# Expert weights gathered as float32 and converted on the way, with the tile list worked off from two places in turn

## What was changed

The 40 converting DMAs and the bfloat16 copies of the expert weights go; the indirect gathers of the expert stage take the float32 weights and convert while they write the buffers. The shared MLP's weights are still converted ahead. The tile list is worked off as 0, 12, 1, 13, 2, ...: buffer 0 has the first half of the list and buffer 1 the second, so tile i-2 is the neighbour of tile i in the list. The order within the GpSimd queue and the waits of the gathers stay.

```diff
+TILE = [i // 2 + (i % 2) * ((NT + 1) // 2) for i in range(NT)]
...
-    wgu_f = [nc.dram_tensor(f"wgu{k}", [E * 128, 2 * NDT * n * 128], F32, kind="ExternalInput").ap()
-             for k, (f0, n) in enumerate(GU_CUT)]
-    wdn_f = [nc.dram_tensor(f"wdn{k}", [E * 128, n * D], F32, kind="ExternalInput").ap()
-             for k, (f0, n) in enumerate(DN_CUT)]
+    wgu = [nc.dram_tensor(f"wgu{k}", [E * 128, 2 * NDT * n * 128], F32, kind="ExternalInput").ap()
+           for k, (f0, n) in enumerate(GU_CUT)]
+    wdn = [nc.dram_tensor(f"wdn{k}", [E * 128, n * D], F32, kind="ExternalInput").ap()
+           for k, (f0, n) in enumerate(DN_CUT)]
...
-    wgu = [nc.dram_tensor(f"wgub{k}", [E * 128, 2 * NDT * n * 128], BF16, kind="Internal").ap()
-           for k, (f0, n) in enumerate(GU_CUT)]
-    wdn = [nc.dram_tensor(f"wdnb{k}", [E * 128, n * D], BF16, kind="Internal").ap()
-           for k, (f0, n) in enumerate(DN_CUT)]
...
-                e.memset(tidx[:, i:i + 1], float(i))
+                e.memset(tidx[:, i:i + 1], float(TILE[i]))
...
-            def cast_expert(x, k):
-
-                i = 5 * x + k
-                e.wait_ge(ex, 256 * (i // 14 + 1) + 13 * (i % 14))
-                rows = slice(128 * x, 128 * (x + 1))
-                if k < len(GU_CUT):
-                    e.dma_start(out=wgu[k][rows], in_=wgu_f[k][rows], max_dma_last_dim=4096).then_inc(ex_cast, 16)
-                else:
-                    k -= len(GU_CUT)
-                    e.dma_start(out=wdn[k][rows], in_=wdn_f[k][rows], max_dma_last_dim=4096).then_inc(ex_cast, 16)
-
-            EX_CASTS = [(x, k) for x in range(E) for k in range(5)]
...
-                casts = EX_CASTS[14 * cc:14 * (cc + 1)]
-                for x, k in casts[:5]:
-                    cast_expert(x, k)
                 scatter(cc)
-                for x, k in casts[5:]:
-                    cast_expert(x, k)
                 add_bo(cc + 1)
...
-            e.wait_ge(ex_cast, 16 * len(EX_CASTS))
...
-                e.dma_start(out=ydr[m], in_=yst[m % 4][:]).then_inc(y_st[m % 4], 16)
+                e.dma_start(out=ydr[NSUB * TILE[m // NSUB] + m % NSUB], in_=yst[m % 4][:]).then_inc(y_st[m % 4], 16)
```

More of the change, by code:

```diff
@@ L343, in build_program @@
         kv_in = [sem(f"kv_in{i}") for i in range(2)]
-        sh_cast, ex_cast = sem("sh_cast"), sem("ex_cast")
+        sh_cast = sem("sh_cast")
         co_in, bo_in, x_in, bo_add = sem("co_in"), sem("bo_in"), sem("x_in"), sem("bo_add")
```

## The program it belongs to

```python
# x: (4, 4096, 1024) float32
x = x + attention(layernorm(x))      # q, k, v and out by 1024x1024 circulants, 16 heads of 64
h = layernorm(x)
scores = softmax(h @ gate_w.T)       # 8 experts
topk_w, topk_i = top_k(scores, 2)    # weights normalised, times 2.5
g = silu(h @ w_gate[e]) * (h @ w_up[e])      # w_gate, w_up: (8, 1024, 1408)
expert_out = g @ w_down[e]                   # w_down: (8, 1408, 1024)
y = combine(topk_w, topk_i, expert_out) + shared_mlp(h)   # shared width 2816
x = x + y
```

## The kernel as it stood

| stretch of core 5, us | what runs | PE busy | ACT busy | granted clock | DMA share |
| --- | --- | --- | --- | --- | --- |
| 200 to 600 | projections, chunk 0 | 359.05 | 239.84 | 0.98 | 0.77 |
| 900 to 1200 | chunks 1, 2 | 243.53 | 237.30 | 0.92 | 0.94 |
| 1200 to 1500 | chunks 2, 3 | 234.42 | 227.18 | 0.90 | 0.92 |
| 1700 to 1850 | end of chunk 3, shared MLP | 129.30 | 84.53 | 0.90 | 0.49 |
| 2400 to 2600 | expert tiles | 194.67 | 28.00 | 1.00 | 0.71 |
| 2700 to 2808 | rows added and stored | 0.00 | 0.00 | 0.50 | 0.80 |

### Its profile

The page is one execution under the profiler, slowest core; times in us unless marked ns, Lnnn a source line. Parts: engine busy times, 40 slices in busy tenths (PEclk is TensorE's granted clock), DMA queues, the critical chain, the costliest instruction groups (busy, mean ns, idle before and its releaser), DMA issues.

```text
span 2807.7 us, 57578 instructions; the slowest of 8 cores (2746.3 to 2807.7 us)
## 1 busy us (share of the span) xinstructions
PE 2323.3 (83%) x22232; PEld 1370.4 (49%) x22232; DVE 725.1 (26%) x1483; ACT 1404.0 (50%) x1454; POOL 374.8 (13%) x432
## 2 busy tenths in 40 slices
PE   4799988958879868888498899889999999999900
PEld 3555555533334534334244335436677677777700
DVE  6532222302212013211022121352222222222223
ACT  4555555667779769788499788510111111111100
POOL 2100000010101000101000110010222222222031
PEclk8999999988989989999799999899999999999955
DMA  9487999379999979999979999255679788793187
GB/s 233 128 153 142 167 157 168 121 213 187 195 187 171 165 179 158 197 191 158 175 128 187 198 193 180 57 189 192 223 229 326 263 281 319 229 323 102 39 254 239
DMA packets 155492, 533.30 MB, mean 190 GB/s; under 512 B 40528, under 2 KB 49760, under 8 KB 132704
## 3 DMA queue, kind: packets, MB, share of 16 engines
q0 software_dynamic: 104304, 276.90, 50.3%
q1 hardware_dynamic: 50928, 252.73, 29.4%
HBM read 574.80 MB, written 196.74 MB: 275 GB/s over the span
## 4 chain that ended last, share of the span: by engine, by line
PE 63%; DMA 17%; ACT 6%; DVE 5%; issue 5%; another core or an unknown queue 3%; SPq 0%; DVEq 0%; POOL 0%; ACTq 0%; POOLq 0%
PE psO L747 9%; PE psS L841 8%; PE psO L913 8%; PE psS L890 8%; PE psP L813 7%; PE psS L896 7%; DMA swg<-swgub 6%; ACT PT L970 5%; PE psP L708 5%; PE psP L820 4%; PE psP L704 4%; DMA QTp<-qd 3%; DMA out<-acc 3%; DMA swd<-swdnb 3%
## 5 line engine op out<-in xcount | busy, mean ns | idle before, releaser
L970 ACT ACTIVATE PT<-psS,consts 128x1024 bf16<-128x1024 f32 x1024 | 1199.9, 1210 | 441.8 <-PE psS L841 394.0
L841 PE MATMUL psS<-QTp,KTp 64*128 64x512 bf16 x2048 | 414.3, 400 | 79.5 <-ACT PT L970 40.6
L747 PE MATMUL psO<-Vp,PT 128*128 128x65 bf16 x8192 | 442.5, 198 | 33.7 <-issue 15.5
L747 PEld LDWEIGHTS psO<-Vp,PT 128*128 128x128 bf16 x8192 | 316.3, 99 | 283.5 <-issue 283.5
L813 PE MATMUL psP<-xn2T,swg 128*128 128x512 bf16 x1408 | 394.6, 395 | 40.1 <-DMA swg<-swgub 28.5
L987 ACT ACTIVATE egs<-psS 128x256 bf16<-128x256 f32 x253 | 94.9, 384 | 595.6 <-PE psS L890 589.4
L841 PEld LDWEIGHTS psS<-QTp,KTp 64*128 64x128 bf16 x2048 | 101.6, 93 | 398.5 <-issue 384.9
L890 PE MATMUL psS<-xeT,egu 128*128 128x256 bf16 x2024 | 263.9, 274 | 13.9 <-ACT egs L987 12.8
L896 PE MATMUL psS<-xeT,egu 128*128 128x256 bf16 x2024 | 263.6, 273 | 1.8 <-DVE eprod L1307 1.8
L913 PE MATMUL psO<-edn,eprod 128*128 128x512 bf16 x1012 | 222.1, 379 | 3.2 <-DVE eprod L1307 1.0
L890 PEld LDWEIGHTS psS<-xeT,egu 128*128 128x128 bf16 x2024 | 197.2, 98 | 47.2 <-issue 19.3
(11 more groups left out here) (157 smaller groups left out, 1379.5 us busy)
## 6 DMA issues: line engine op xcount, KB each, us to landing
swg<-swgub SPq DMA_DIRECT2D x88, 512.0 KB
xs<-zero SPq DMA_DIRECT2D x16, 2048.0 KB, 20.7
wgub<-wgu POOLq DMA_DIRECT2D x16, 2048.0 KB
Vp<-vd SPq DMA_DIRECT2D x24, 1040.0 KB, 19.6
KTp<-kd SPq DMA_DIRECT2D x24, 1024.0 KB, 15.8
yd<-yst SPq DMA_DIRECT2D x46, 512.0 KB
swd<-swdnb SPq DMA_DIRECT2D x16, 1408.0 KB, 8.6
xst<-xf SPq DMA_DIRECT2D x8, 2048.0 KB, 15.4
```

The lines of the kernel that those rows point to most:

```text
L747: ins = e.matmul(psO[:, 512 * h + 65 * qb:512 * h + 65 * qb + 65], PT[:, u % 4, 512 * h + 128 * qb:512 * h + 128 * qb + 128], Vp[n % 2][:, ...
L841: ins = e.matmul(psS[u % 2][:, 512 * h:512 * h + 512], KTp[b][rows, kt * 128:(kt + 1) * 128], QTp[b][rows, qsl], start=True, stop=True, ti ...
L970: e.activation(PT[:, u % 4, :], psS[u % 2][:], AF.Exp, bias=C_M12, scale=C_EIGHTH).then_inc(ex, 1)
```

## Timing with the edit

Run time went up by 0.71%.

The changed kernel takes 2817.15 us (median of 19 runs, 2806.31 to 3021.74) against 2797.08 us for the kernel before in the same 19 rounds; the ratio is 1.0071 with a 95% interval of 1.0046 to 1.0096. It is 0.7% slower: by the 2% bound no change, while I had forecast 2960 us. The runs above 2950 us are ones in which one die ran at a lower granted clock; the ratio leaves them out.

The account below looks back on a forecast made before the run. Full DMA engines bound attention, then TensorE and ScalarE; converting gathers stall the expert stage. 2808 - 150 (attention) + 260 (expert changes) + 60 (start) = 2978, stated as 2960 us, 8 in 10 for 2790 to 3130.

Parts of the forecast that it names:

- Attention gains 150 us: Attention chunks 1 to 3: without conversions filling the DMA engines and delaying loads, 1200 us shrink to about 1050.
- 60 us at the start of the expert stage: Start of the expert stage: a delayed shared-weight load and a late set 1 together add 60 us.
- 25 us for the shared weights: Start of the expert stage: set 0 delays the shared-weight load, already waiting 20.74 us, by perhaps 25 us more.
- 35 us for set 1: Start of the expert stage: the second set of expert weights arrives some 35 us late.
- each change of expert stalls TensorE by some 37 us; 7 x 37 = 260 us: Expert stage: tokens queued behind a whole set, due at about 51 us, land at about 88; seven changes cost 260 us.
- 130 GB/s: Expert stage: converting write rate taken from the old conversions, 11.47 MB in 55.3% of 160 us; a set needs about 66 us.
- My own way to the other side: Expert stage: gathers convert at the plain read rate, about 50 us a set, 15 us a stall; time about 2785 us.
- That fewer sets are loaded helps little: Expert stage, new tile order: fewer sets help little, since loads come in bursts and one buffer's time is too short.

## Looking back

### Why the prediction was wrong in size and right in its parts

**The main cause of the outcome.** The change made the kernel 20 us slower where I had forecast about 150, because two large effects nearly cancel. Taking the conversions out of attention ends it 159.5 us earlier (last exponential at 1616.5 instead of 1776.0 us, median core); gathering float32 in the expert stage gives 171.2 us back, 34.3 us ahead of the first expert product and 136.9 us between the first and the last. With an eighth of the conversions and plain bfloat16 gathers (one expert's weights for all tiles), in either order of tiles, the gain stayed and the loss was gone: attention ended at 1619 to 1622 us, the other two stretches took 173 to 175 and 701 to 702 us, and the kernel took 2652.35 us in list order and 2671.62 us from two places, against 2803.14 us for the kernel before beside them.

**"Attention gains 150 us" was right,** and so was its reason, that loads queue behind the conversions in full DMA engines. The DMA share from 600 to 900 us fell from 1.00 to 0.45. When the 40 conversions were kept with all their waits but moved an eighth of the rows, attention ended at 1621.6 us, so neither the issues nor the order of GpSimd's queue had held it up. What stays is the work of the two engines: from 600 to 1600 us TensorE is busy for 912.84 and ScalarE, at 1.2 us per exponential, for 899.81 of 1000 us on the changed kernel's slowest core, against 804.30 and 776.94 before.

```profile
600.00:1600.00 1000.00, 912.84 (x9945) 444.07 (x9946) 206.39 (x407) 899.81 (x829) 85.50 (x61) 0.96 0.43 138
```

**"60 us at the start of the expert stage" was about right:** 34.3 us until the first expert product, and 17.3 us (core 3) or 20.9 us (core 5) of waiting for the tokens of tile 1, together 52 to 55 us. Its two parts were off in opposite ways, so that this sum came out is partly luck: I had 25 us for the shared weights and 35 us for set 1. The 20.74 us that I took for a wait was the time from the load's issue to its landing; TensorE had waited for 5.0 us in the kernel before, and waits for 20.4 us for these weights and 5.8 us for the next ones in the changed kernel.

**The step that failed: "each change of expert stalls TensorE by some 37 us; 7 x 37 = 260 us".** The mechanism is as stated, tokens behind a whole set, but the term was sized wrongly. On the slowest core six changes cost 107.5 us, 17.9 us each; on core 5 seven cost 114.9 us, 16.4 us each. With these 115 us in place of 260 the sum comes to 2808 - 160 + 115 + 53 = 2816 us, against 2817.15 us measured. That the two are so near is partly luck: from the 2797.08 us that the kernel before took in the same rounds, the sum would be 2805. The cause of the wrong size is the rate. I took 130 GB/s written, from conversions that write to DRAM while K, V, Q and shared weights are loaded beside them and the engines are full. The gathers of the expert stage convert faster. The queues of the changed kernel from 2155 to 2209 us, core 3, while a set is loading (packets, MB written, share of 16 engines):

```profile
DMA packets 1149, 9.91 MB, mean 184 GB/s; under 512 B 144, under 2 KB 144, under 8 KB 528
...
q0 software_dynamic: 859, 8.83, 96.7%
q1 hardware_dynamic: 288, 1.05, 5.1%
```

8.83 MB in 96.7% of 54 us is 169 GB/s written, 338 GB/s read, so a set takes 51 us of all engines and not 66. Issued at 2147.93 us, the set and the tokens behind it had landed at 2208.5 us, 60.6 us after the first issue, where I had reckoned 81. The start of the load (8 us into the tile two back, I said 7) and the due time (50 us into it, I said 51) were right, so an error of 20 us in the landing became one of 20 us in a stall of 37. A wait is the difference of two near numbers, and takes the whole error of each. My own way to the other side, a gather at the plain rate of bytes read, about 50 us a set and 15 us a stall, was what happened; I gave it too little weight. The trace of the kernel before bears it out: from 2050 to 2200 us, core 5, its plain bfloat16 gathers wrote

```profile
q0 software_dynamic: 4343, 36.38, 72.9%
```

which is 333 GB/s for bytes read and written alike, next to 338 GB/s read by the converting gather. At that rate the 17.3 MB that a converting set reads take 52 us: a row of the expert stage, and not one of the attention stage, would have priced the set.

By the Trainium skill, "DMA: Bandwidth & Descriptors", section "Bandwidth", one core's share of the HBM is about 358 GB/s; an estimate from that page is 48 us for the 17.3 MB that a set reads. The trace's 51 us and 338 GB/s read are within 6% of that.

**That the tokens' place in the queue makes the stall** was argued then and is shown now. With the tokens issued ahead of the two down pieces, and nothing else changed, the kernel took 2744.3 us, 73 us less than the changed kernel's 2817.15 and 0.9807 of the kernel before that it was measured beside, and no wait for weights came up in their place. The Trainium skill, "DMA: Bandwidth & Descriptors", section "Two DMAs through the same engine are not ordered", says that within one queue of one DMA engine descriptors start in order. The trace fits that: the tokens of a change, issued at 2173.85 us, land 34.65 us later, behind the set, though they are only 0.5 MB.

**"That fewer sets are loaded helps little" was wrong.** It holds for plain gathers, where the intervals of the two orders overlap (2652.35 and 2671.62 us). With converting gathers in list order the kernel took 3049.94 us: 16 sets instead of 9 on core 5, 297.6 us of waits for tokens instead of 135.8, an expert stage of 1058.3 instead of 839.1 us. Without the new order the change would have been 8.7% slower and not 0.7%.

### What to carry to other kernels

A conversion taken out of one stage turns up in the stage that reads the data: price it there with the rate of that transfer (destination, dtype, what runs beside it), and not with the rate of the old one. Where one queue serves both large weights and small inputs, ask which of the two is due first; the cheap repair here was to issue 0.5 MB of tokens ahead of 2.88 MB of weights that were due later. When a forecast hangs on a load minus the time it may hide behind, compute it at both ends of the plausible rate before giving chances.

### What the runs showed of the hardware that I had not expected

Converting float32 to bfloat16 by DMA went at 169 GB/s written from DRAM into the on-chip buffers (8.83 MB in 96.7% of 54 us), and from DRAM to DRAM at 118 to 165 GB/s. The 130 GB/s of the prediction (11.47 MB in 55.3% of 160 us) had 2.1 MB of plain token rows in it, which the same queue scattered in that time. Two stretches with conversions alone in GpSimd's queue are 700 to 750 us of the kernel before, where the DMA engines are full, and 640 to 720 us of the kernel with an eighth of the conversions, where they are not (core 5 in both; packets, MB written, share of 16 engines):

```profile
q0 software_dynamic: 1841, 3.69, 62.4%
q0 software_dynamic: 464, 0.82, 6.2%
```

That is 118 and 165 GB/s. Writing to DRAM is thus not slower by itself. Plain loads took 38.0% of the engines in both stretches; what differs is that the engines are full in the first, and that a conversion is an eighth as large in the second. Which of the two it is was not separated.

The granted clock fell in the waits for tokens, and that cost a little more. Windows of the changed kernel, core 3, around the end of the tile's products and the wait for the tokens of the next:

```profile
2180.00:2190.00 10.00, 10.00 (x94) 8.97 (x92) 2.47 (x6) 2.30 (x6) 1.00 (x1) 1.00 0.97 178
2190.00:2200.00 10.00, 0.31 (x3) 0.03 (x1) 0.42 (x1) 0.00 (x0) 0.99 (x1) 0.72 1.04 177
2200.00:2210.00 10.00, 1.26 (x13) 1.29 (x14) 0.07 (x1) 0.00 (x0) 0.00 (x0) 0.50 1.04 201
```

It is 1.00 (2.4 GHz) while TensorE is busy, and 0.50 (1.2 GHz) in the last 10 us of the wait of 18.4 us. The down products that follow take 10.00 us instead of 9.67, and 10.68 us after the longer wait of 25.0 us that ended at 2265 us. Over its expert stage core 5's TensorE is busy for 702.22 us, against 690.76 us in the kernel before, for the same 5412 matmuls.
